# The graph layer's loop over pairs: a pair's output, relu and residual moved into the next pair's iteration, softmax in units of twice the size, residual added by TensorE

## What was changed

- The output products of pair n-1, its relu, the way back to tokens and the add to `xres` run inside iteration n, between the scores of pair n. The transposes of the weights (`weights_to_rows`) stay at the end of iteration n. The first and last pair are written out beside the loop, which has 6 iterations now, and an `end` holds the last pair's output.
- The values of pair n move from the end of iteration n-1 into iteration n.
- The softmax runs in 4 units of 128x640 (both directions of a tile), in two PSUM buffers of two banks each; `AFFS`, the number of score buffers in SBUF, goes from 3 (of 320) to 2 (of 640).
- The self features in `outp` are added by TensorE, as a product with the identity that opens the accumulation of `out`; ScalarE's relu reads PSUM. VectorE's adds fall away.
- ScalarE takes over two copies of VectorE, the flags `nzb` and the rounded keys `kbd_hi`. The 8 products that spread the keys become 2. The edge biases are split in two, the mask ahead of the keys and the rest behind them.

```diff
-        bank = [ctx.enter_context(nc.psum_tensor(f"g_bank{i}", [P, 512], F32)) for i in range(8)]
+        bank = ([ctx.enter_context(nc.psum_tensor(f"g_bank{i}", [P, 512], F32)) for i in range(4)]
+                + [ctx.enter_context(nc.psum_tensor(f"g_duo{i}", [P, 2, 512], F32)) for i in range(2)])
...
-        AFFS = 3
-        NU = TILES * 2
+        AFFS = 2
+        NU = TILES
...
-        aff = sb("aff", [P, AFFS, H, NK])
-        e = sb("e", [P, NU, H, NK])
-        mx = sb("mx", [P, AFFS, H])
-        den = sb("den", [P, NU, H])
+        aff = sb("aff", [P, AFFS, 2, H, NK])
+        e = sb("e", [P, NU, 2, H, NK])
+        mx = sb("mx", [P, AFFS, 2, H])
+        den = sb("den", [P, NU, 2, H])
...
-        aff_bank = [4 + u % 4 for u in range(NU)]
-        order = ([(f"aff{u}", aff_bank[u], "B") for u in range(4)] + [("xt0", 0, "F"), ("xt1", 1, "F"), ("nz", 2, "F")]
-                 + [("aff4", aff_bank[4], "B"), ("s0", 3, "F"), ("s1", 0, "F")]
-                 + [(f"aff{u}", aff_bank[u], "B") for u in range(5, NU)]
-                 + [("q0", 1, "F"), ("q1", 2, "F"), ("q2", 3, "F"), ("q3", 0, "F"), ("k", 1, "F")]
-                 + [(f"wt{i}", (2, 3, 0, 1)[i % 4], "B") for i in range(2 * G)] + [("out0", 4, "B"), ("out1", 5, "B")]
-                 + [("v0", 2, "F"), ("v1", 3, "F"), ("back0", 6, "B"), ("back1", 7, "B")])
...
+        order = ([("aff0", 4, "B"), ("aff1", 5, "B"), ("xt0", 0, "F"), ("xt1", 1, "F"), ("out0", 2, "P"), ("out1", 3, "P"),
+                  ("aff2", 4, "B"), ("nz", 0, "F"), ("back0", 1, "P"), ("back1", 2, "P"), ("s0", 3, "F"), ("s1", 0, "F"),
+                  ("aff3", 5, "B"), ("v0", 1, "B"), ("v1", 2, "B"), ("q0", 3, "F"), ("q1", 0, "F"), ("q2", 1, "F"),
+                  ("q3", 2, "F"), ("k", 3, "F")] + [(f"wt{i}", i % 4, "B") for i in range(2 * G)])
...
-            with eng.Fori(0, PAIRS - 1) as n:
-                step(Kind(loop_, n), n)
-            end(END)
+            step(FIRST, 0, False, True)
+            with eng.Fori(1, PAIRS - 1) as n:
+                step(Kind(loop_, n - 1), n, True, True)
+            step(END, PAIRS - 1, True, False)
+            end(FINAL, PAIRS - 1)
...
-                i, d = u // 2, u % 2
                 out, done = kind.take(pe, f"aff{u}")
-                for c in range(C):
-                    t, at = slice(i * P, (i + 1) * P), c * HC * NK
-                    mm = mm3(pe, out[:, at:at + HC * NK], q_hi[:, d * C + c, t], q_lo[:, d * C + c, t],
-                             kbd_hi[:, i // BT, d * C + c], kbd_lo[:, i // BT, d * C + c], True, True)
+                for d in range(2):
+                    for c in range(C):
+                        t, at = slice(u * P, (u + 1) * P), c * HC * NK
+                        mm = mm3(pe, out[:, d, at:at + HC * NK], q_hi[:, d * C + c, t], q_lo[:, d * C + c, t],
+                                 kbd_hi[:, u // BT, d * C + c], kbd_lo[:, u // BT, d * C + c], True, True)
                 mm.then_inc(done, 1)
...
-                for i in range(2 * G - 4, 2 * G):
-                    kind.read(pe, f"wt{i}")
+            def output(kind, n):
+
+                kind.earlier_read(pe, range(4))
+                pe.wait_ge(kept, n + 1)
                 for c in range(C):
                     out, done = kind.take(pe, f"out{c}")
+                    pe.matmul(out[:], ident[:], outp[:, c], start=True, stop=False, skip_group_check=True)
                     for b in range(2):
                         for d in range(2):
                             for gg in range(2):
                                 g = 2 * c + gg
                                 mm = pe.matmul(out[64 * gg:64 * gg + GH * DH, b * N:(b + 1) * N], vbd[:, d, b, g],
-                                               wt[:, d, g, b * N:(b + 1) * N], start=(d == 0), stop=(d == 1))
+                                               wt[:, d, g, b * N:(b + 1) * N], start=False, stop=(d == 1),
+                                               skip_group_check=True)
                     mm.then_inc(done, 1)
 
...
-                pe.wait_ge(relu_out, C * (n + 1))
+                for c in range(C):
+                    kind.read(pe, f"out{c}")
...
-            def step(kind, n):
-                for u in range(4):
-                    scores(kind, n, u)
-                x_features(kind, n + 1)
-                nonzero(kind, n + 1)
-                scores(kind, n, 4)
-                self_features(kind, n + 1)
-                for u in range(5, NU):
-                    scores(kind, n, u)
-                queries(kind, n + 1)
-                keys(kind, n + 1)
-                output(kind, n)
-                values(kind, n + 1)
-                back_to_tokens(kind, n)
...
+            def step(kind, n, prev, nxt):
+                scores(kind, n, 0)
+                scores(kind, n, 1)
+                if nxt:
+                    x_features(kind, n + 1)
+                if prev:
+                    output(kind, n - 1)
+                scores(kind, n, 2)
+                if nxt:
+                    nonzero(kind, n + 1)
+                if prev:
+                    back_to_tokens(kind, n - 1)
+                if nxt:
+                    self_features(kind, n + 1)
+                scores(kind, n, 3)
+                values(kind, n)
+                if nxt:
+                    queries(kind, n + 1)
+                    keys(kind, n + 1)
+                else:
+                    modulation(2)
+                weights_to_rows(kind, n)
+
+            def end(kind, n):
...
             def self_features(kind, n):
 
-                src, done = kind.full(dve, "nz")
-                v.tensor_copy(nzb[:], src[:]).then_inc(done, 1)
                 kind.read(dve, "nz")
...
                 kind.read(dve, "k")
+                if not isinstance(n, int) or n > 0:
+                    dve.wait_ge(kbd_split, 2 * n)
                 for b in range(2):
-                    for i in range(2 * C):
-                        last = v.tensor_tensor(kbd[:, b, i].rearrange("p (h m) -> p h m", h=HC),
-                                               k_f[:, i, b].unsqueeze(1).to_broadcast([P, HC, NK]),
-                                               sel8[:].unsqueeze(2).to_broadcast([P, HC, NK]), ALU.mult)
+                    last = v.tensor_tensor(kbd[:, b].rearrange("p i (h m) -> p i h m", h=HC),
+                                           k_f[:, :, b].unsqueeze(2).to_broadcast([P, 2 * C, HC, NK]),
+                                           sel8[:].unsqueeze(1).unsqueeze(3).to_broadcast([P, 2 * C, HC, NK]), ALU.mult)
                 last.then_inc(st_chain, 1)
-                dve.wait_ge(st_chain, n + 1)
-                v.tensor_copy(kbd_hi[:], kbd[:]).then_inc(kbd_split, 1)
+
+            def keys_rest(n):
                 dve.wait_ge(kbd_split, 2 * n + 1)
                 v.tensor_tensor(kbd_lo[:], kbd[:], kbd_hi[:].bitcast(F32), ALU.subtract).then_inc(kbd_split, 1)
...
-                v.tensor_tensor(a, src[:, 0:H * NK].rearrange("p (h m) -> p h m", h=H),
-                                keep[:, u].unsqueeze(1).to_broadcast([P, H, NK]), ALU.mult).then_inc(done, 1)
+                v.tensor_tensor(a, src[:, :, 0:H * NK].rearrange("p d (h m) -> p d h m", h=H),
+                                keep[:, u].unsqueeze(2).to_broadcast([P, 2, H, NK]), ALU.mult).then_inc(done, 1)
                 kind.read(dve, f"aff{u}")
-                soft(v.tensor_tensor(a, a, shift[:, u].unsqueeze(1).to_broadcast([P, H, NK]), ALU.add))
+                soft(v.tensor_tensor(a, a, shift[:, u].unsqueeze(2).to_broadcast([P, 2, H, NK]), ALU.add))
...
-            def add_output(kind, n):
-
-                for c in range(C):
-                    src, done = kind.full(dve, f"out{c}")
-                    v.tensor_tensor(outp[:, c], src[:], outp[:, c], ALU.add).then_inc(done, 1)
...
-            def step(kind, n):
-                for u in range(NU):
-                    biased_scores(kind, n, u)
-                    if u >= 2:
-                        denominators(n, u - 2)
-                    if u == 1:
-                        row_sums(n + 1)
-                    if u == 4:
-                        dve.wait_ge(kept, n + 1)
-                        self_features(kind, n + 1)
-                denominators(n, NU - 2)
-                denominators(n, NU - 1)
-                edges(n + 1)
-                keys(kind, n + 1)
-                add_output(kind, n)
-                values(kind, n + 1)
-                add_x(kind, n)
-
...
+            def step(kind, n, prev, nxt):
+                biased_scores(kind, n, 0)
+                biased_scores(kind, n, 1)
+                if nxt:
+                    row_sums(n + 1)
+                denominators(n, 0)
+                biased_scores(kind, n, 2)
+                if prev:
+                    add_x(kind, n - 1)
+                if nxt:
+                    dve.wait_ge(kept, n + 1)
+                    self_features(kind, n + 1)
+                denominators(n, 1)
```

(259 more changed lines are left out.)

33 lines of the change are left out of this document (17 added, 16 removed).

## The program it belongs to

```python
B, N, F, H, NONGT, NEG = 16, 256, 256, 16, 20, -9e15

def attention(self_feat, cond_adj, label_bias, Wq, bq, Wk, bk, Wout, bout):
    kv = self_feat[:, :NONGT]
    qh = (self_feat @ Wq.T + bq).reshape(B, N, H, F // H)
    kh = (kv @ Wk.T + bk).reshape(B, NONGT, H, F // H)
    aff = jnp.einsum('bnhd,bmhd->bnhm', qh, kh) * (1.0 / np.sqrt(F // H))
    aff = jnp.where(cond_adj[:, :, None, :] > 0, aff, NEG) + label_bias[:, :, None, :]
    w = jax.nn.softmax(aff, axis=-1)
    out_t = jnp.einsum('bnhm,bmf->bnhf', w, kv)
    out = jnp.einsum('bnhf,hgf->bnhg', out_t, Wout) + bout.reshape(H, F // H)
    return out.reshape(B, N, F)

def graph_layer(v, q, adj):                        # adj: B x N x N x 11, int32
    row_zero = v.sum(-1) == 0
    q_exp = jnp.where(row_zero[..., None], 0.0, q[:, None, :])
    self_feat = jnp.concatenate([v, q_exp], -1) @ W_self.T + b_self
    output = self_feat
    for d in range(2):
        A = (adj if d == 0 else jnp.swapaxes(adj, 1, 2))[:, :, :NONGT, :]
        output = output + attention(self_feat, A.sum(-1), A @ w_bias + b_bias,
                                    Wq[d], bq[d], Wk[d], bk[d], Wout[d], bout[d])
    return v + jax.nn.relu(output)
# then three transformer layers (qkv, softmax attention, projection, MLP with gelu)
```

## The kernel as it stood

| | us |
|---|---|
| median of 3 runs | 2127.02 (2111.77 to 2138.3) |
| the profiled execution: its time / its span | 2133.01 / 2131.2 |
| TensorE, VectorE, ScalarE, GpSimd busy over the span | 1889.2, 1437.3, 1046.6, 839.2 |
| graph loop: first and last of the 8 copies of the self features (`outp<-st`) start at | 54.8, 409.0 |
| last add to `outp` of the last pair starts at | 440.0 |

### Profiler output for the unedited kernel

One profiled execution on the slowest core, in us unless ns is written; L12 is line 12 of the kernel. 1 busy time (PEld: TensorE's weight loads), 2 busy tenths in 40 slices (PEclk: granted clock), 3 DMA queues, 4 the chain that ended last, 5 costly groups with the idle time before them and its releaser, 6 DMA issues.

```text
span 2131.2 us, 40071 instructions
## 1 busy us (share of the span) xinstructions
PE 1889.2 (89%) x13144; PEld 1385.8 (65%) x13144; DVE 1437.3 (67%) x2762; ACT 1046.6 (49%) x1613; POOL 839.2 (39%) x764
## 2 busy tenths in 40 slices
PE   7877777747799999999999999998899999999997
PEld 6766666635566666666666666666666666666665
DVE  6777787746767666676676776667667676666721
ACT  2444444313254555545565455545455545655463
POOL 2445454432234333334354343343335343333432
PEclk8677787766799999999999999999999999999997
DMA  3200000045435542254432555225434355423600
GB/s 138 74 27 27 27 27 17 0 92 64 49 42 62 60 55 34 35 75 62 60 77 33 60 60 61 31 33 74 62 50 78 42 61 60 53 33 36 110 12 20
DMA packets 100665, 110.59 MB, mean 52 GB/s; under 512 B 13529, under 2 KB 91369, under 8 KB 100329
## 3 DMA queue, kind: packets, MB, share of 16 engines
q1 hardware_dynamic: 100584, 109.55, 34.6%
HBM read 28.09 MB, written 4.24 MB: 15 GB/s over the span
## 4 chain that ended last, share of the span: by engine, by line
PE 48%; DVE 17%; issue 8%; ACT 4%; DVEq 1%; DMA 1%; SPq 1%; POOL 0%; ACTq 0%; POOLq 0%
PE t_lin L1063 7%; PE t_lin L1067 6%; PE t_lin L1064 6%; DVE t_mx L1460 5%; PE t_avb L1157 5%; PE t_scb L1119 5%; PE t_lin L1204 4%; PE t_scb L1146 3%; PE t_lin L1205 3%; PE t_lin L1210 3%; ACT t_prob L1672 2%; DVE xres L1495 2%; DVE t_h L1428 2%; DVE t_stats L1364 2%; PE t_lin L1167 1%
## 5 line engine op out<-in xcount | busy, mean ns | idle before, releaser
L1460 DVE TENSOR_REDUCE t_mx<-t_scb 128x4 f32<-128x1024 f32 x384 | 451.0, 1216 | 117.9 <-PE t_scb L1119 117.9
L1672 ACT ACTIVATE t_prob<-t_scb 128x1024 f32<-128x1024 f32 x384 | 377.9, 1037 | 263.3 <-PE t_scb L1146 262.8
L1726 POOL TENSOR_TENSOR t_g_lo<-t_gl,t_g_hi 128x512 fp32r<-128x512 f32 x192 | 247.3, 1288 | 432.2 <-ACT t_gl L1648 432.2
L1647 ACT ACTIVATE t_g_hi<-t_lin,t_bias 128x512 fp32r<-128x512 f32 x192 | 132.0, 688 | 456.8 <-PE t_lin L1067 456.8
L1726 POOL TENSOR_TENSOR t_h_lo<-t_h,t_h_hi 128x512 fp32r<-128x512 f32 x144 | 189.5, 1334 | 383.5 <-DVE t_h_hi L1414 225.7
L1063 PE MATMUL t_lin<-t_h_hi,t_w_hi 128*128 128x512 f32 x576 | 246.5, 428 | 6.8 <-DVE t_h_hi L1419 2.5
L1064 PE MATMUL t_lin<-t_h_hi,t_w_lo 128*128 128x512 f32 x576 | 229.4, 398 | 0.0
L1157 PE MATMUL t_avb<-t_prob,t_vaug 128*32 128x256 f32 x3072 | 207.4, 388 | 1.2 <-ACT t_oe L1676 1.2
L1204 PE MATMUL t_lin<-t_g_hi,t_w_hi 128*128 128x512 f32 x384 | 170.7, 444 | 23.1 <-DVE t_h L1428 23.1
L1119 PE MATMUL t_scb<-t_kp,t_qp 49*128 49x256 f32 x1536 | 159.0, 320 | 36.0 <-DVE t_mx L1460 22.9
L1119 PEld LDWEIGHTS t_scb<-t_kp,t_qp 49*128 49x128 f32 x1536 | 110.4, 194 | 113.8 <-issue 57.1
(11 more groups left out here) (183 smaller groups left out, 3705.4 us busy)
## 6 DMA issues: line engine op xcount, KB each, us to landing
t_qp<-t_qk_hi SPq DMA_DIRECT2D x192, 128.0 KB
t_kp<-t_qk_hi SPq DMA_DIRECT2D x192, 128.0 KB
t_qp<-t_qk_lo SPq DMA_DIRECT2D x96, 128.0 KB
t_kp<-t_qk_lo SPq DMA_DIRECT2D x96, 128.0 KB
g_adj<-in_adj SPq DMA_DIRECT2D x8, 880.0 KB, 4.5
t_prob<-in_tw SPq DMA_DIRECT2D x21, 256.0 KB, 3.8
xres<-in_x SPq DMA_DIRECT2D x8, 512.0 KB, 5.1
out_x<-xres SPq DMA_DIRECT2D x8, 512.0 KB, 3.2
```

Source lines behind the costliest of these rows:

```text
L1460: v.tensor_reduce(mx[:, b, :, p], scb[u % SC][:].rearrange("p s (i k) -> p s i k", i=BT), AX_X, ALU.max).then_inc(mx_free, 1)
L1672: a.activation(prob[:, r:r + SIDES], scb[u % SC][:], ACT.Exp).then_inc(exped, 1)
L1726: g.tensor_tensor(lo, src, hi.bitcast(F32), ALU.subtract).then_inc(done, 1)
```

## A guess before measuring

The prediction took TensorE, at about 41 us, to bound the new graph loop with part of the waits staying: 43 us per iteration, 7.5 us saved times seven, 53 us, start and last pair even; 2127 - 53 = 2074 us, range 2045 to 2108.

## Measured

Run time went down by 3.9%.

The kernel after takes 2042.52 us (median of 4, 2033.59 to 2049.45), the kernel before 2126.56 us (median of 4, 2111.77 to 2138.3): a ratio of 0.9606, 95% interval 0.9531 to 0.9681, or 84 us less. It lies just under the predicted range. Beside the experiments 14 of 21 executions of the kernel before took 2122 to 2134 us at a granted TensorE clock of 0.922 to 0.927 over the whole execution, and 7 took 2089 to 2095 us at 0.937 to 0.946; against these 7 the kernel after takes about 47 us less.

A forecast was written before the change was run, and what follows sets the result against it.

The forecast's parts named there:

- The waits at the end of the iteration, 9.5 us: VectorE's four waits for TensorE's output products and values, together 9.5 us, would have softmax work to fall into.
- VectorE falls to about 34 us: VectorE's busy time in a graph iteration, 39.53 us before, was to fall to about 34 us.
- The two copies that went to ScalarE: Two copies taken from VectorE and given to ScalarE in the graph loop, estimated at 1.5 us together.
- The fixed cost of the softmax instructions: On VectorE 40 softmax instructions become 20; up to 0.2 us of each one saved, about 3 us.
- Two identity products cost about 2.3 us: On TensorE two added 128x512 products by the identity, priced from 573 ns per 256 columns, about 2.3 us.
- TensorE comes to about 41 us and bounds the loop at 43 us: TensorE's 38.75 us per graph iteration comes to about 41 us and bounds the loop; part of the waits stays, 43 us.
- Start and last pair about even: Outside the seven graph iterations, the start and the last pair were to change the time by about nothing.
- The other side: In-order TensorE's waits and identity products add to the chain instead of filling gaps, 2 to 3 us per pair: 2147 us.

## Review

### Why the prediction was too cautious

The prediction said 2074 us, 53 us less than before, from an iteration that goes from 50.6 to 43 us; the kernel took 2042.5 us, 84 us less, from an iteration of 38.3 us.

**The main cause of the measured gain has two parts of like size: TensorE's clock, 37 us, and the restructured work, 47 us.** The kernel before with idle matmuls in TensorE's waits, and nothing else changed, took 2089.6 us in place of 2126.6. In the loop before, TensorE waits for VectorE, ScalarE and GpSimd in several places of an iteration and then runs the next work at 1.2 GHz: the output products, the work ahead of the next pair's values, took 7.09 us so, and 3.67 us at 2.4 GHz. One iteration in which they ran at 2.4 GHz took 46.5 us, the six others of that trace 50.4 to 52.3 us.

The restructured loop does without idle matmuls. TensorE's waits in the traced iteration before were 5.6, 2.75, 2.5 and 0.85 us, 11.7 us together; in the loop after they come to about 4 us per iteration, the longest 2.6 us, and the output products stand right behind other products. The granted clock over the seven iterations goes from 0.76 to 0.91. It is not held throughout: in one iteration after, the first identity product took 1.92 us where others took 1.02 to 1.13. The Trainium skill's page "TensorE: Matmul & The Clock Gate" (Part 1) says that "activity releases the throttle"; the traces agree: with idle matmuls in the waits the output products of the kernel before ran at a granted clock of 1.00, without them, where they took 7.09 us, at 0.50.

**The other 47 us come from the deeper stage, 25.5 us, and from the rest of the change, 21.6 us.** The deeper stage is a pair's output run in the next pair's iteration. The kernel after with that stage undone, and with idle matmuls to hold the clock, took 2068.0 us, 25.5 us more than the kernel after. The remaining 21.6 us (2089.6 - 2068.0) are everything else: larger softmax units, the residual on TensorE, the copies on ScalarE and the smaller moves. The shares hold for this order: with the output in a pair's own iteration, holding the clock was worth 12.7 us (2080.8 - 2068.0).

Point by point:

- *The waits at the end of the iteration, 9.5 us, fall into other work.* Right in the traced iteration after: VectorE has 4.4 us of waits, none for the output, 2.2 of them for ScalarE's rounding of the keys. In another it waited 3.2 us for scores that stand behind the output on TensorE. And 9.5 us was no fixed price: in the next iteration of the same trace the output products ran at 2.4 GHz and the four waits were 4.7 us.
- *VectorE falls to about 34 us.* Right: 33.3 us busy in the traced iteration. The two copies that went to ScalarE, put at 1.5 us, took 0.69 and 0.83 us in the trace before. The fixed cost of the softmax instructions, put at 3 us per pair, was near: with VectorE's softmax instructions cut in halves the iteration grew by 2.5 us and the kernel took 12.7 us more.
- *Two identity products cost about 2.3 us.* Right as a duration: the pairs took 1.02 and 1.13 us, 2.2 us in all.
- *TensorE comes to about 41 us and bounds the loop at 43 us.* This is the step that failed. It took TensorE's 38.75 us, measured at a granted clock of 0.76, as work that stays what it is, and added 2.3. The trace before has the same work at 34.6 us in the iteration with the clock at 0.85. Measured after: 34.6 us at 0.91, the identity products included. That 34.6 us is no bound shows in two runs. 3 us more on VectorE alone, its softmax instructions cut in halves, lengthened the iteration by 2.5 us. And in one pair of iterations at about the same clock, with the identity products off TensorE and the adds back on VectorE, TensorE had 2.2 us less to do and the iteration was still 1.2 us longer (38.7 against 37.5 us); that kernel as a whole took 11 us more, but its clock over the seven iterations was lower too (0.86 against 0.91). In the traced iteration VectorE's 34.0 us, short gaps included, and its 4.4 us of waits make up the 38.4 us.
- *Start and last pair about even.* Right: of the 89.8 us that the graph layer lost in the profiled executions, 86 are in the seven iterations, and about 4 outside them.
- *The other side, waits and identity products adding to the chain, 2147 us.* It didn't happen: in one traced passage through scores, transposes, identity and output products TensorE was busy for 9.37 us of 9.40.

What stays open: why the kernel before has the low clock for its output products in one iteration and not in the next. The waits are the same (2.50 and 0.85 us, then 2.54 and 0.85 us), and in both the clock fell to 0.50 in the transposes between them; in the first it stayed there, in the second it was back at 1.00 for the output products. No run told these apart, and no execution of the kernel before at 2089 to 2095 us was traced. How the 21.6 us share out among units, residual, copies and the smaller moves was measured only from the side of the kernel after (12.7 us for the units, 11 us for the residual with some clock in it); together these are more than 21.6 and leave nothing for the rest, so they overlap or hold some clock. That VectorE's relief is the gain is shown for the units, and for the residual in one pair of iterations only.

### What to carry to other kernels

Where a loop has TensorE wait for other engines, price its work at both clocks before you call it a bound. One instruction group at two durations in the same trace (here 7.09 and 3.67 us) is the sign that shorter waits can give back more than the waits themselves. Look at several iterations, not one, and at the granted clock by stretch. Idle matmuls in the waits (47 per iteration here), with nothing else changed, measure how much of a later gain is the clock.

### What the runs showed that was not expected

The same iteration of the same program had two lengths within one execution, by whether TensorE's clock had fallen ahead of its last products: 46.5 and 50.4 to 52.3 us in the kernel before, 42 and 48 us in the kernel after with the output in a pair's own iteration. And 47 idle matmuls per iteration, 12.7 us of TensorE's time (2.76, 5.20, 3.59 and 1.17 us), cost nothing that shows: with them the kernel before took 2087.5 to 2091.0 us in ten executions, its own best being 2088.8 us.
